# Experts' results scattered into a table ordered by token while the experts run, in place of gathers in the stage behind them

**Profiler page.** How to read it: one execution, slowest core, us unless ns; L and a number is a source line. 1 busy time by engine, 2 the same in 40 slices (tenths; PEclk the granted TensorE clock), 3 DMA queues, 4 the chain that set the end, 5 groups by cost and what they waited for, 6 DMA issues and landing times. The chain is left out here.

```text
span 1939.3 us, 49592 instructions
## 1 busy us (share of the span) xinstructions
PE 1824.2 (94%) x19996; PEld 1352.1 (70%) x19996; DVE 1243.9 (64%) x2978; ACT 883.3 (46%) x1685; POOL 655.3 (34%) x761
## 2 busy tenths in 40 slices
PE   4899999999999999999899999968998999999988
PEld 2566666667888888888656667746666788888753
DVE  5667667647666667666452223237786888888866
ACT  1444444445555555555432223345663454444435
POOL 1111111113333333333215510066640444444547
PEclk9999999999999999999999999979999999999989
DMA  8000000000000000000010003111110000000001
GB/s 303 1 2 0 0 0 0 1 1 1 1 1 0 0 0 0 0 0 1 17 60 27 27 16 118 68 34 28 25 23 26 2 3 3 3 3 2 3 6 39
DMA packets 31366, 40.94 MB, mean 21 GB/s; under 512 B 5225, under 2 KB 25501, under 8 KB 30708
## 3 DMA queue, kind: packets, MB, share of 16 engines
q1 hardware_dynamic: 27124, 31.98, 5.1%
q0 software_dynamic: 4096, 6.83, 1.6%
HBM read 28.31 MB, written 12.06 MB: 21 GB/s over the span
## 5 line engine op out<-in xcount | busy, mean ns | idle before, releaser
L154 POOL TENSOR_TENSOR rstd<-var_eps,minus_half 128x2 f32<-128x2 f32 (+1 forms) x116 | 92.3, 795 | 402.8 <-DVE var_eps L148 402.6
L1050 POOL TENSOR_TENSOR xa_probs<-xa_probs,xa_total 128x512 f32<-128x512 f32 x128 | 133.0, 1039 | 196.4 <-DVE xa_total L1091 191.7
L1096 DVE TENSOR_REDUCE xa_top<-ps 128x4 f32<-128x512 f32 x128 | 88.1, 688 | 128.0 <-PE ps L915 126.7
L1011 ACT ACTIVATE xa_probs<-xa_probs 128x512 f32<-128x512 f32 x128 | 80.8, 631 | 157.5 <-DVE xa_probs L1099 157.5
L904 PEld LDWEIGHTS ps<-xa_kvT,pack_latent 128*128 128x128 f32 x512 | 96.5, 190 | 65.9 <-issue 43.8
L915 PE MATMUL ps<-xa_kvT,xa_qT 128*128 128x128 f32 x1024 | 135.3, 275 | 0.0
L931 PE MATMUL ps<-xa_probsT,xa_kv 128*128 128x512 f32 x256 | 133.2, 602 | 1.9 <-ACT xa_attnT L1020 1.8
L374 PE MATMUL ps<-la_h2T,pack_moe 128*128 128x512 f32 x256 | 129.8, 616 | 3.3 <-ACT la_hid L573 3.3
L904 PE MATMUL ps<-xa_kvT,pack_latent 128*128 128x256 f32 x512 | 130.6, 380 | 1.4 <-PEq L343 1.4
L387 PEld LDWEIGHTS ps<-pack_moe,la_hid 128*128 128x128 f32 x1024 | 119.9, 192 | 14.1 <-issue 12.0
L915 PEld LDWEIGHTS ps<-xa_kvT,xa_qT 128*128 128x128 f32 x1024 | 124.5, 192 | 0.1
(11 more groups left out here) (352 smaller groups left out, 4091.3 us busy)
## 6 DMA issues: line engine op xcount, KB each, us to landing
expert_weights<-experts_dram SPq DMA_DIRECT2D x8, 768.0 KB, 4.6
slot_rows<-zeros SPq DMA_DIRECT2D x1, 2560.0 KB
expert_rows<-slot_rows SPq DMA_DIRECT2D x8, 320.0 KB, 3.1
result_rows<-ex_result SPq DMA_DIRECT2D x8, 320.0 KB, 2.6
pack_moe<-moe_dram SPq DMA_DIRECT2D x1, 2312.0 KB
pack_latent<-latent_dram SPq DMA_DIRECT2D x1, 2050.0 KB, 13.6
pack_latent<-biased_dram SPq DMA_DIRECT2D x1, 2048.0 KB, 7.6
out_dram<-X SPq DMA_DIRECT2D x8, 256.0 KB, 2.3
```

The lines of the kernel that those rows point to most:

```text
L154: pool.tensor_tensor(m.rstd[:, 0:tiles], m.var_eps[:, 0:tiles], m.minus_half[:, 0:tiles], ALU.pow).then_inc(sem.rstd, 1)
L1050: pool.tensor_tensor(probs[:, u % 4], probs[:, u % 4], over(total[:, u % 4], 2, KEYS), ALU.mult).then_inc(probs_ready, 1)
L1096: dve.tensor_reduce(top[:, s % 4], scores, AX.X, ALU.max).then_inc(top_ready, 1)
```

**Timings so far.**

| what | value |
|---|---|
| median of 3 runs | 1927.43 us (1925.38 to 1937.48) |
| profiled execution | 1941.09 us, span 1939.3 us, mean granted clock 0.986 |
| busy over the span | TensorE 94%, VectorE 64%, ScalarE 46%, GpSimd 34% |
| last scatter of rows to the experts' slots issued | 1125.53 us; GpSimd is then idle until 1265.91 us |
| first expert rows loaded by SyncE | issued from 1127.65 us |
| last store of results issued | 1260.85 us (a store's median from issue to landing is 2.6 us) |
| next stage's first work on SyncE, VectorE, TensorE | 1265.16, 1265.29, 1265.36 us |
| first rows of that stage turned by TensorE | 1277.46 us |
| load of 320 KB of expert rows, linear | median 3.1 us from issue to landing |

**Computes.**

```python
def _L0_ffn_ref(x, router_w, rg, ru, rd, sg, su, sd):
    E, K = (8, 2)
    T = b * s                                   # 4096 tokens
    capacity = max(int(1.25 * T / E), 1)        # 640
    xn = xf * rsqrt(mean(xf * xf, -1) + eps)
    probs = softmax(xn @ router_w.T, axis=-1)
    topk_p, topk_i = top_k(probs, K)
    rw = topk_p / sum(topk_p, -1)
    one_hot = one_hot(topk_i, E)
    wdense = (one_hot * rw[..., None]).sum(1)
    sel = one_hot.sum(1).T.astype(bool)
    dispatch = argsort(~sel, axis=1, stable=True)[:, :capacity]
    valid = arange(capacity)[None, :] < sel.sum(1)[:, None]
    xg = xf[dispatch]                           # 8 experts x 640 rows
    gate = silu(einsum('ech,ehi->eci', xg, rg))
    up = einsum('ech,ehi->eci', xg, ru)
    eout = einsum('eci,eih->ech', gate * up, rd)
    contrib = eout * (take(wdense.T, dispatch) * valid)[..., None]
    routed = zeros_like(xf).at[dispatch.reshape(-1)].add(contrib.reshape(-1, h))
    shared = silu(x @ sg) * (x @ su) @ sd
    return shared + routed
...
    x = x + _L0_ffn_ref(_layernorm(x), ...)
    x = x + _L1_attn_ref(_layernorm(x), ...)    # causal attention, 16 heads of 8
```

**Change tried.** A row in the slot table grows from 128 to 144 numbers (`ROW`). Number 128 is the row's pair number, twice the token plus 0 or 1 for the first or second choice; GpSimd writes it beside the rows before each half of the scatters, and waits for the first half to have landed before it writes the second. Empty slots keep a number out of bounds. With an expert's rows the pair numbers arrive too; GpSimd copies them to integers and, as soon as ScalarE has copied a part of the result (now three parts: two tiles, two tiles, one), scatters it tile by tile to a table of 8,192 rows ordered by token and choice, which is cleared to zero at the start of the kernel. SyncE no longer stores results or waits for them before the next loads. Gate and up units run by half rather than by block of the hidden width, and the down products of the first two tiles run ahead of the turning of the next expert's rows. In the causal stage SyncE waits for the scatters and loads both results of 256 tokens with one linear transfer a step; the 64 gathers are gone, and GpSimd combines and takes the root of one step after the other.

```diff
@@ -42,6 +42,7 @@
 CT = CAP // P
+ROW = D + P // 8
 QUARTER = P // 4
...
@@ -354,10 +355,11 @@
 
-                sp.wait_ge(m.zeros_ready, 1)
+                sp.wait_ge(m.zeros_ready, 2)
                 sp.dma_start(m.slot_rows.rearrange("(c p) d -> p c d", p=P), over(m.zeros[:], 1, SLOTS // P))\
                     .then_inc(m.slots_cleared, 16)
-                sp.dma_start(m.result_rows[SLOTS:], m.zeros[0:1, :]).then_inc(m.slots_cleared, 16)
+                sp.dma_start(m.result_pairs.rearrange("(c p) d -> p c d", p=P), over(m.zeros[:, 0:D], 1, 2 * TILES))\
+                    .then_inc(m.slots_cleared, 16)
 
...
@@ -1313,9 +1316,14 @@
                 pool.tensor_tensor(inverse_rms[:], mean_square[:], half_power[:], ALU.pow).then_inc(rms_ready, 1)
+                pool.wait_ge(m.loaded_shared, 32)
                 pool.wait_ge(m.slots_cleared, 32)
...
                 for j in range(2):
+                    if j == 1:
+                        pool.wait_ge(scattered, 16 * T)
+                    pool.tensor_copy(m.share_rows[:, :, D], w["pair_ids"][:, j, :]).then_inc(numbered, 1)
+                    pool.wait_ge(numbered, j + 1)
                     for t in range(T):
...
@@ -1522,30 +1530,28 @@
         result_ready = sem("result_ready")
-        stored = [sem("stored_even"), sem("stored_odd")]
+        index_ready = sem("index_ready")
+        landed = m.results_landed
 
...
             return m.ps[:, first:first + 2, :].rearrange("p a n -> p (a n)")[:, 0:CAP]
+
+        def down_tiles(c, tiles):
+
+            at = P * (c % 2 if c < 4 else 2)
+            return bank(DOWN_BANK + c // 2 % 2)[:, at:at + P * tiles]
 
...
             def _(sp):
-                def store(e, k, results):
-                    sp.wait_ge(result_ready, results)
-                    sp.dma_start(slot_tiles(m.result_rows[0:SLOTS], e), result[:, k]).then_inc(stored[k], 16)
-
                 with sp.Fori(0, E1 // 2 - 1) as i:
                     for k in range(2):
-                        store(2 * i + k, k, 2 * i + k + 1)
-                        sp.wait_ge(stored[k], 16 * (i + 1))
+                        sp.wait_ge(result_ready, PARTS * (2 * i + k + 1))
+                        sp.wait_ge(index_ready, 2 * i + k + 1)
                         load_rows(sp, m, 2 * i + k + 2, k)
                         load_weights(sp, m, 2 * i + k + 2, k)
-                for k in range(2):
-                    store(E1 - 2 + k, k, E1 - 1 + k)
-                for k in range(2):
-                    sp.wait_ge(stored[k], 16 * (E1 // 2))
 
...
@@ -1553,16 +1559,23 @@
                     for c in range(CT):
-                        mm = pe.transpose(bank(ROWS_BANK + c // GT)[:, P * (c % GT):P * (c % GT) + P], rows[:, k, c, :],
+                        mm = pe.transpose(bank(ROWS_BANK + c // GT)[:, P * (c % GT):P * (c % GT) + P], rows[:, k, c, 0:D],
                                           w["ident"][:])
                     mm.then_inc(turned, 1)
+
+                def down(e, k, tiles):
+                    for c in tiles:
+                        for f in range(FR):
+                            mm = pe.matmul(down_tiles(c, 1), mid[:, f, P * c:P * c + P], down_w[:, k, f, :],
+                                           start=(f == 0), stop=(f == FR - 1))
+                    mm.then_inc(down_done, 1)
 
...
                     for n in range(UNITS):
-                        f, half = n // 2, n % 2
+                        half, f = n // FR, n % FR
 
...
@@ -1570,17 +1583,15 @@
                         mm.then_inc(gate_up_done, 1)
+                    reach(pe, result_ready, count(e, PARTS, 0))
+                    pe.wait_ge(mid_ready, count(e, UNITS, FR))
+                    down(e, k, (0, 1))
                     if ahead >= 1:
                         turn_rows(later(e, 1), 1 - k)
-                    reach(pe, result_ready, count(e, 1, 0))
-                    for c in range(CT):
-                        if c in (0, 2):
-                            pe.wait_ge(mid_ready, count(e, UNITS, UNITS - 1 + c // 2))
-                        for f in range(FR):
-                            mm = pe.matmul(bank(DOWN_BANK + c // GT)[:, P * (c % GT):P * (c % GT) + P],
-                                           mid[:, f, P * c:P * c + P], down_w[:, k, f, :],
-                                           start=(f == 0), stop=(f == FR - 1))
-                    mm.then_inc(down_done, 1)
+                    pe.wait_ge(mid_ready, count(e, UNITS, UNITS))
+                    down(e, k, (2, 3))
+                    pe.wait_ge(result_ready, count(e, PARTS, 1))
+                    down(e, k, (4,))
 
...
@@ -1590,6 +1601,11 @@
                     act.activation(xT[:], slots_of(ROWS_BANK), ACT.Copy).then_inc(xT_ready, 1)
+
+                def results(e, k, c, tiles):
+                    act.wait_ge(down_done, count(e, PARTS, c // 2 + 1))
+                    act.activation(result[:, k, c:c + tiles].rearrange("p c d -> p (c d)"), down_tiles(c, tiles), ACT.Copy)\
+                        .then_inc(result_ready, 1)
 
...
@@ -1599,14 +1615,30 @@
                             .then_inc(silu_ready, 1)
+                    act.wait_ge(index_ready, count(e, 1, 1))
+                    results(e, k, 0, 2)
                     if ahead >= 1:
                         rows_turned(later(e, 1))
-                    act.wait_ge(down_done, count(e, 1, 1))
-                    act.activation(result[:, k].rearrange("p c d -> p (c d)"), slots_of(DOWN_BANK), ACT.Copy)\
-                        .then_inc(result_ready, 1)
+                    results(e, k, 2, 2)
+                    results(e, k, 4, 1)
 
...
                 run_steps(act, E1, body)
+
+            @block.gpsimd
+            def _(pool):
+                for e in range(E1):
+                    k = e % 2
+                    pool.wait_ge(loaded[k], 32 * (e // 2 + 1))
+                    reach(pool, landed[k], 16 * CT * (e // 2))
+                    pool.tensor_copy(pair_index[:, k, :], rows[:, k, :, D]).then_inc(index_ready, 1)
+                    pool.wait_ge(index_ready, e + 1)
+                    for c in range(CT):
+                        pool.wait_ge(result_ready, PARTS * e + c // 2 + 1)
+                        pool.indirect_dma_start(
+                            out=m.result_pairs, out_offset=bass.IndirectOffsetOnAxis(ap=pair_index[:, k, c:c + 1], axis=0),
+                            in_=result[:, k, c, :], in_offset=None, bounds_check=2 * TOKENS - 1, oob_is_err=False)\
+                            .then_inc(landed[k], 16)
 
...
@@ -1769,6 +1800,14 @@
                     sp.dma_start(mask_bits[SEQ * par:SEQ * par + SEQ, :], m.dram["mask"]).then_inc(loaded_mask, 16)
+                for k in range(2):
+                    sp.wait_ge(m.results_landed[k], 8 * E1 * CT)
+                for step in range(STEPS):
+                    if step >= SETS:
+                        sp.wait_ge(combined, ADDS * (step - SETS + 1))
+                    sp.dma_start(got[:, step % SETS].rearrange("p t j d -> p t (j d)"),
+                                 m.result_pairs.rearrange("(t p j) d -> p t (j d)", p=P, j=2)[:, 2 * step:2 * step + 2])\
+                        .then_inc(gathered[step % SETS], 16)
                 sp.wait_ge(offsets_copied, 1)
...
@@ -2091,36 +2130,21 @@
             def _(pool):
-                def gather(step, which):
-
-                    if step >= SETS and which[0] == 0:
-                        pool.wait_ge(combined, ADDS * (step - SETS + 1))
-                    for n in which:
-                        j, t = n // 2, 2 * step + n % 2
-                        pool.indirect_dma_start(
-                            out=got[:, step % SETS, n, :], out_offset=None, in_=m.result_rows,
-                            in_offset=bass.IndirectOffsetOnAxis(ap=m.pair_slots[:, j, t:t + 1], axis=0))\
-                            .then_inc(gathered[step % SETS], 16)
-
-                def gather_number(n):
-                    if n < PAIRS * STEPS:
-                        gather(n // PAIRS, (n % PAIRS,))
-
                 def weigh(step):
-                    rows = got[:, step % SETS].rearrange("p (j t) d -> p j t d", j=2)
-                    pool.wait_ge(gathered[step % SETS], 16 * PAIRS * (step // SETS + 1))
-                    pool.tensor_tensor(rows, rows, over(m.pair_weights[:, :, 2 * step:2 * step + 2], 3, D), ALU.mult)\
+                    weights = m.pair_weights[:, :, 2 * step:2 * step + 2].rearrange("p j t -> p t j")
+                    pool.wait_ge(gathered[step % SETS], 16 * (step // SETS + 1))
+                    pool.tensor_tensor(got[:, step % SETS], got[:, step % SETS], over(weights, 3, D), ALU.mult)\
                         .then_inc(combined, 1)
...
                     pool.wait_ge(combined, ADDS * step + 1)
-                    pool.tensor_tensor(got[:, step % SETS, 0:2, :], got[:, step % SETS, 0:2, :], got[:, step % SETS, 2:4, :], ALU.add)\
```

(74 more changed lines are left out.)

**Outcome.** The kernel needs nearly the same time, 0.45% less.

The changed kernel took 1918.05 us (median of 8 runs, 1913.85 to 1922.22), the kernel before 1927.04 us (8 runs, 1922.38 to 1937.48). The ratio is 0.9955, 95% interval 0.9938 to 0.9971: 9 us, or 0.45%, faster.

What follows compares the result with a forecast made beforehand. The prediction took TensorE to bound the kernel around the change. It summed 3 (first rows) + 2.5 (second rows) + 1 (gathers) + 3 (clock) to about 10 us, giving 1918 us, 8 times in 10 between 1905 and 1929.

Steps and rivals of the forecast that it cites:

- the seam: Passage from the experts' last result copy to the causal stage's first rows on TensorE, where the forecast put the time.
- first rows 3: Start of the causal stage: first rows reach TensorE about 3 us earlier, held by its own preparation of keys.
- clock 3: Granted clock, 0.82 and 0.83 from 1262 to 1330: a shorter idle stretch gives back 0 to 6 us, taken as 3.
- the second rows: Start of the causal stage: second rows no longer wait for four more gathers, 2 to 3 us gained.
- the gathers: Causal stage from 1330 on: 64 gather issues (62.7 us) ride along beside busy TensorE; removal gains perhaps 1 us.
- the experts' order: Experts' stage: TensorE busy 101.52 of 103 us, so the new order of gate, up and down wins almost nothing.
- The stage starts 0.6 us earlier.: Causal stage's start: three scatters follow the last copies, to about 1263.3, yet it starts some 0.6 us earlier.
- First product 4 us earlier: Start of the causal stage: a linear load of some 2.5 us puts the first product near 1268, 4 us earlier.
- The way to the other side: Experts' scatters delay copies and loads by 1.5 us an expert and the clock stays low: about 1933 us.

**Why the prediction was right in its total and wrong in its reasons.**

The forecast was 1918 us, and 1918.05 us were measured. But it put nearly all of the gain into the seam between the experts and the causal stage and the clock behind it, and the seam as a whole became longer. Of the 9.5 us that it added up, 6 us (first rows 3, clock 3) turned out as losses, 2.5 us (the second rows) held, and the last 1 us (the gathers) stood where over 6 us came; another 3.7 us came from the experts' order, which it had at almost nothing. That the sum is right all the same is luck.

**The main cause.** The causal stage runs faster because GpSimd no longer works at the moment of VectorE's norm, for which TensorE waits in every step. This is worth about 6 us of the 9 us. Each step of 256 tokens begins with two norms, whose rows TensorE then turns. In ten steps in a row (from the fifth turning of rows to the fifteenth), with the same 2,681 matmuls, the changed kernel took 104.1 us. The kernel with before's causal stage and only the experts' order changed took 110.5 us, with norms of 633 in place of 338 ns on the average: 6.3 us more, of which two norms a step explain 5.9; its granted clock was 0.98 in place of 1.00 in them. Four variants of the changed kernel, one trace each, show what it is about those gathers:

- With 64 idle gathers put back, spread over the steps, the ten steps took 108.9 us, with norms of 584 ns. The two norms explain it: 0.49 us a step, of 0.47 measured. The kernel took 1928.5 us, level with the kernel before (ratio 0.9999).
- With 52 gathers placed behind the norm the ten steps took 104.2 us, although GpSimd was as busy in them (70.9 us in place of 72.4 us). The kernel took 1921.95 us.
- With plain multiplications on GpSimd in place of gathers the norms took 795 ns and the kernel 1939.8 us.
- With four more linear loads a step, issued by SyncE, the ten steps took 104.2 us and the kernel 1918.4 us.

So it is not the traffic but GpSimd's activity beside the norm.

The Trainium skill, SBUF — State Buffer, section SBUF: two separate sides, says that VectorE and GpSimd share one pair of memory ports under an exclusive lock when VectorE runs in a two-port mode or reads two inputs from that memory, and that "the other fully blocks". The traces are in keeping with it: a pair of norms took 1.18 us beside a gather, 1.32 us beside a multiplication, and 0.59 us with GpSimd idle. That the norm runs in such a mode, and so that the port is the reason, no run here shows.

**The experts' order, "almost nothing to win".** This step failed. It alone made the kernel 3.7 us faster (ratio 0.9981, interval 0.997 to 0.9991), and the trace shows an expert at 13.63 us in place of 14.08: TensorE no longer waits for VectorE's last product (2.8 us over the stage) or for a load (1.6 us) before it turns the next rows. I had read TensorE's 101.52 busy of 103 us as a full engine. The Trainium skill, Trainium Kernel Development and Optimization, section Performance Expectations, calls matmul busy time a bad metric for how close a kernel is to roofline, because matmuls are pipelined. The trace agrees: busy rose from 98.6% to 100% of the stretch of 103 us, the pace of an expert by 3.3%.

**"The stage starts 0.6 us earlier."** This was the largest miss. It starts 9.29 us behind the last result copy in place of 4.34 us, 4.95 us later. I had the three scatters behind the last copy right in number, but their end at 1263.3; the last ended at 1265.14. And I let the next stage follow 1.3 us behind them, at 1264.6. It came 4.9 us behind them, at 1270.03. With the scatters replaced by the old stores, which leaves the results out of token order, the distance was 4.32 us again, and the kernel took 1915.0 us, by the ratios 4 us less than with scatters.

**"First product 4 us earlier, first rows 3 us earlier."** Both came later: the product by 2.2 us and the rows by 3.5 us, counted from the last copy. The term itself was right in kind: from the start of the stage to the first product it was 4.38 us in place of 7.14 us.

**"The second rows no longer wait for four more gathers: 2 to 3 us more."** This holds: from the first rows to the second it was 7.29 us (1280.85 to 1288.14) in place of 9.95 us (1277.46 to 1287.41).

**"The gathers ride along, perhaps 1 us."** The direction holds, the size does not. From the third rows turned to the last, the changed kernel took 141.15 us (1297.88 to 1439.03). The kernel with before's causal stage and only the experts' order changed took 146.1 us (1295.40 to 1441.49). That is 4.9 us, five times the term, and the ten steps above alone won 6.3 us. I had counted GpSimd's 62.7 us of issues as its own and not asked whom they hold up.

**"The clock gives back 3 us."** Not seen. The granted clock of 1262 to 1290 us was 0.70 in place of 0.82, that of 1290 to 1330 us 0.87 in place of 0.83; the stretch as a whole gave nothing back. From the third to the fifth rows, with the same matmuls, the changed kernel took 26.5 us at a granted clock of 0.81, the one with only the experts' order changed 25.1 us at 0.93. For the same two steps the variant with four more linear loads, in all else the changed kernel, took 23.9 us at 0.93. Against these two the lower clock goes with 1.4 to 2.6 us lost, and none was given back.

**The way to the other side** that I named, scatters holding up copies and loads by 1.5 us an expert, did not happen inside the stage: an expert takes 13.63 us with scatters and with stores.

**The account.** Order of the experts' work: 3.7 us. The rest of the change: 0.9981 to 0.9955, or 5.0 us. The traces put that rest as 3.4 us lost up to the first rows (20.1 against 16.7 us behind the last copy) and 8.6 us won from there to the last rows (158.2 against 166.8 us), a net of 5.2 us. The 8.6 us are 3.6 us up to the third rows (2.6 of them the second rows' shorter wait), 1.4 us lost to the fifth at the lower clock, and 6.3 us in the ten steps of the main cause. Behind the last rows turned the changed kernel's trace is another 1.2 us shorter (48.8 against 50.0 us to the next stage's first product with the probabilities), which has no cause shown.

**What stays open.** Which part of the 4.95 us is the landing of the last scatter and which the barrier's wait for GpSimd was not taken apart. The Trainium skill, Perfetto Trace Analysis, section DMA Instruction — SWDGE (GPSIMD), says that the profile's end of such an instruction is that of the descriptors, not of the transfer. The distance of 4.9 us from the last scatter's recorded end to the next stage is in keeping with it but does not show it. The kernel with the gathers put back lost 8.5 us by the ratios, and the ten steps hold only 4.7 us of it. Its trace lost 4.6 us more behind the last turned rows, most of it in a gap of 5.3 us in TensorE's stream beside the transfer of the bias table, where the changed kernel has 2.0 us. The one with the gathers behind the norm lost 2.5 us in the same place (51.4 in place of 48.8 us). What makes that place longer was not tried, so for these microseconds the time of the kernel with the gathers back does not speak for the norm. Nor was the cause of the many short gaps in before's one trace tried.

**What to carry to other kernels.**

Work moved onto or off GpSimd is to be priced by what VectorE does at that moment: look in the timeline for VectorE instructions on the path that take far longer than their fastest instance, and for what GpSimd runs beside them. A gather does not have to go; here it was nearly enough to hold it until the norm was done. Look at what is the last work ahead of a barrier: here indirect scatters on GpSimd in that place cost 4 to 5 us against one linear store. And judge an engine's fullness by the time of one unit of work (one expert, one step) rather than by its busy share.

**What the runs showed of the hardware that I had not expected.**

- Plain multiplications of 128x512 on GpSimd, 1.05 us each, slowed the neighbour's norm more than gathers of 1.00 us did: 795 against 584 ns on the average, 338 ns alone.
- VectorE's other instructions did not change beside GpSimd's work: the maximum over the scores in PSUM took 1,223 ns with gathers and 1,221 ns without, and the statistics of a tile 280 ns in both.
- A stage whose last work is an indirect scatter started 4.9 us behind that scatter's recorded end, where a stage behind a linear store of 320 KB started 4.3 us behind the copy that fed the store.
